# One decoder layer on one core: a new static order on five engines, without the unread products

## The edit

Almost all slots are new, with the order within each operation's list kept, and the list of the unread products is empty. The code that reads the plan is the same. The diff is cut to the lists that act up to the first expert products.

```diff
-    "states": (226, 309, 408, 548, 686, 697, 868, 878),
-    "out_product": (235, 334, 458, 572, 693, 784, 874, 965),
+    "states": (223, 236, 424, 472, 684, 697, 795, 886),
+    "out_product": (231, 319, 461, 575, 693, 791, 881, 974),
...
-    "scans": (293, 403, 518, 644, 740, 831, 923, 1012),
-    "bounce": (301, 412, 523, 649, 745, 834, 928, 1018),
+    "scans": (288, 393, 524, 657, 748, 839, 928, 1019),
+    "bounce": (295, 400, 529, 662, 751, 843, 933, 1024),
...
-    "pv": (359, 487, 597, 707, 807, 900, 988, 1068),
-    "h_n": (365, 494, 605, 718, 814, 906, 995, 1074),
+    "pv": (352, 490, 600, 721, 812, 903, 985, 1073),
+    "h_n": (374, 498, 609, 726, 818, 910, 1000, 1079),
...
-    "l1": (463, 475, 482, 501, 506, 517, 529, 531, 543, 555, 561, 574, 584, 587, 591, 607, 630, 633, 647, 648, 655,
+    "l1": (468, 471, 499, 501, 514, 516, 525, 530, 551, 553, 561, 577, 582, 592, 610, 612, 631, 642, 645, 655, 661,
...
-    "values": (123, 131, 139, 289, 338, 450, 457, 462),
-    "load_ctx": (2, 3, 63, 67, 132, 140, 160, 355),
-    "w_hi": (174, 85, 197),
-    "w_lo": (300, 294, 333),
+    "values": (20, 89, 265, 268, 330, 405, 440, 467),
+    "load_ctx": (0, 1, 3, 44, 49, 237, 269, 273),
+    "w_hi": (338, 247, 365),
+    "w_lo": (351, 345, 370),
...
-    "step_mm": (0, 13, 20, 28, 36, 43, 54, 62, 69, 76, 82, 88, 95, 102, 110, 118, 124, 133, 141, 146, 154, 162,
-        171, 177, 181, 188, 194, 200, 204, 210, 214, 220, 240, 253, 264, 297, 308, 328, 356, 367, 373, 378, 386,
+    "step_mm": (0, 14, 22, 30, 37, 45, 56, 65, 72, 78, 84, 91, 100, 109, 117, 122, 128, 134, 140, 149, 156, 164,
+        170, 176, 180, 186, 191, 196, 201, 207, 212, 217, 243, 254, 289, 307, 314, 327, 346, 356, 363, 372, 395,
...
-    "fill": (364, 60, 227, 135, 388, 73, 246, 332, 185, 155, 256, 8, 357, 262, 395, 321, 22, 398, 242, 252, 10,
-        254, 158, 354, 182, 248, 347, 218, 221, 324),
+    "fill": (),
```

More of the change, by code:

```diff
@@ L31 @@
 PLAN = {
[L32 to L46, removed]
[3 rows of a table removed]
-    "base_a": (None, 64, 119, 178, 238, 368, 448, 495),
-    "ctx_copy": (163, 285, 316, 455, 209, 232, 384, 429),
-    "ctx_gates": (195, 310, 326, 470, 230, 280, 415, 433),
@@ L53 @@
-    "ctx_gates_out": (213, 317, 329, 476, 231, 284, 421, 441),
-    "residual_base": (233, 327, 418, 445, 612, 681, 873, 961),
-    "states": (226, 309, 408, 548, 686, 697, 868, 878),
-    "out_product": (235, 334, 458, 572, 693, 784, 874, 965),
[7 rows of a table removed]
[L64 to L72, removed]
-    "scans": (293, 403, 518, 644, 740, 831, 923, 1012),
-    "bounce": (301, 412, 523, 649, 745, 834, 928, 1018),
-    "a_cols": (305, 425, 545, 663, 751, 855, 933, 1024),
-    "a_cols_out": (307, 428, 550, 670, 753, 859, 953, 1027),
-    "mask": (319, 435, 559, 673, 757, 862, 954, 1031),
@@ L78 @@
-    "arg": (336, 460, 567, 684, 773, 871, 964, 1047),
-    "qk": (339, 404, 521, 642, 772, 866, 976, 1053),
-    "decay_exp": (341, 466, 571, 690, 775, 875, 969, 1050),
[3 rows of a table removed]
-    "h_n": (365, 494, 605, 718, 814, 906, 995, 1074),
[L85 to L89, removed]
[7 rows of a table removed]
@@ L97 @@
-    "route": (443, 570, 678, 774, 863, 955, 1049, 1112),
[10 rows of a table removed]
-    "relu": (471, 481, 497, 513, 522, 524, 533, 539, 552, 563, 573, 579, 588, 598, 614, 622, 636, 640, 650, 653,
[9 rows of a table removed]
[L118 to L123, removed]
@@ L124 @@
-    "ctx_turn": (37, 83, 129, 205, 260, 302, 322, 391),
-    "value_means": (12, 34, 116, 193, 269, 320, 323, 396),
-    "values": (123, 131, 139, 289, 338, 450, 457, 462),
-    "load_ctx": (2, 3, 63, 67, 132, 140, 160, 355),
-    "w_hi": (174, 85, 197),
-    "w_lo": (300, 294, 333),
[L130 to L133, removed]
-    "step_mm": (0, 13, 20, 28, 36, 43, 54, 62, 69, 76, 82, 88, 95, 102, 110, 118, 124, 133, 141, 146, 154, 162,
-        171, 177, 181, 188, 194, 200, 204, 210, 214, 220, 240, 253, 264, 297, 308, 328, 356, 367, 373, 378, 386,
-        402, 420, 430, 437, 444, 453, 461, 474, 498, 516, 535, 544, 553, 560, 594, 603, 618, 625, 639, 662, 667),
@@ L137 @@
-    "step_th": (9, 15, 23, 31, 38, 47, 58, 65, 72, 78, 84, 90, 97, 106, 112, 120, 127, 136, 142, 148, 156, 167,
-        173, 179, 183, 190, 196, 202, 206, 211, 216, 222, 243, 255, 267, 303, 311, 331, 358, 369, 375, 381, 389,
-        411, 422, 432, 440, 447, 456, 464, 479, 502, 520, 538, 546, 556, 566, 600, 606, 621, 628, 645, 664, 669),
-    "step_w": (11, 16, 25, 33, 40, 49, 61, 66, 74, 79, 87, 93, 100, 108, 115, 122, 128, 138, 144, 150, 159, 169,
-        176, 180, 186, 191, 198, 203, 208, 212, 219, 225, 249, 257, 274, 306, 313, 335, 360, 371, 376, 383, 394,
-        416, 427, 434, 442, 451, 459, 468, 493, 510, 526, 541, 549, 557, 577, 601, 610, 623, 631, 657, 666, 671),
@@ L143 @@
-    "ctx_evac": (42, 91, 143, 217, 272, 312, 325, 409),
-    "rest_turn": (104,),
-    "rest_out": (125,),
-    "load_small": (4,),
-    "load_group": (5, 30, 318, 343, 532, 580, 701, 792),
-    "load_rows": (137, 0, 46, 6, 26),
-    "load_w1": (51, 1),
-    "load_w2": (351, 166),
-    "fill": (364, 60, 227, 135, 388, 73, 246, 332, 185, 155, 256, 8, 357, 262, 395, 321, 22, 398, 242, 252, 10,
-        254, 158, 354, 182, 248, 347, 218, 221, 324),
+    "load_chunk": (None, None, 6, 21, 67, 99, 138, 233),
@@ new lines @@
+    "prep_stats0": (None, None, 18, 43, 93, 124, 211, 250),
+    "prep_stats1": (None, None, 23, 51, 98, 132, 218, 253),
+    "prep_aggr": (None, None, 29, 58, 102, 139, 225, 320),
+    "prep_rstd": (None, None, 34, 62, 106, 142, 256, 323),
+    "prep_norm0": (None, None, 46, 71, 121, 185, 278, 337),
+    "prep_norm1": (None, None, 54, 77, 127, 222, 280, 357),
+    "prep_turn": (None, 15, 64, 94, 135, 228, 282, 381),
+    "prep_xt": (None, 19, 69, 98, 144, 232, 285, 387),
+    "prep_inp0": (None, 32, 73, 104, 165, 244, 290, 394),
@@ new lines @@
+    "prep_inp1": (None, 35, 79, 129, 167, 248, 291, 397),
+    "prep_inp_out": (None, 40, 87, 133, 174, 255, 296, 399),
+    "prep_gate0": (None, 47, 96, 141, 181, 262, 316, 409),
+    "prep_gate1": (None, 52, 101, 145, 183, 287, 382, 413),
+    "prep_gate_out": (None, 55, 107, 160, 204, 299, 396, 454),
[3 rows of a table added]
+    "base_a": (None, 66, 123, 177, 234, 335, 452, 523),
+    "ctx_copy": (90, 284, 303, 465, 216, 272, 371, 412),
+    "ctx_gates": (198, 298, 312, 474, 220, 279, 403, 443),
+    "ctx_gates_out": (206, 301, 315, 481, 226, 281, 408, 446),
@@ new lines @@
+    "residual_base": (229, 271, 378, 505, 691, 712, 731, 915),
+    "states": (223, 236, 424, 472, 684, 697, 795, 886),
+    "out_product": (231, 319, 461, 575, 693, 791, 881, 974),
[7 rows of a table added]
+    "q_turn": (266, 358, 496, 608, 725, 817, 909, 1001),
+    "q_out": (267, 362, 500, 611, 728, 820, 912, 1003),
+    "q_heads0": (297, 368, 515, 630, 742, 825, 925, 1015),
+    "q_heads1": (305, 402, 534, 632, 755, 854, 935, 1028),
+    "gates": (270, 367, 503, 620, 730, 823, 914, 1004),
+    "gates_bias": (274, 373, 509, 626, 736, 828, 918, 1007),
@@ new lines @@
+    "softplus": (276, 376, 511, 640, 738, 830, 920, 1009),
+    "log_sigmoid": (283, 384, 521, 650, 741, 833, 924, 1014),
+    "rows": (286, 390, 522, 654, 745, 836, 926, 1017),
+    "scans": (288, 393, 524, 657, 748, 839, 928, 1019),
+    "bounce": (295, 400, 529, 662, 751, 843, 933, 1024),
+    "a_cols": (306, 414, 550, 671, 760, 850, 936, 1027),
+    "a_cols_out": (308, 415, 562, 675, 763, 853, 947, 1035),
+    "mask": (311, 418, 563, 678, 766, 856, 948, 1037),
+    "arg": (325, 433, 574, 692, 781, 870, 957, 1052),
@@ new lines @@
+    "qk": (322, 423, 537, 658, 779, 865, 952, 1057),
+    "decay_exp": (332, 463, 580, 694, 783, 879, 961, 1061),
[3 rows of a table added]
+    "h_n": (374, 498, 609, 726, 818, 910, 1000, 1079),
+    "h_square": (383, 506, 617, 733, 826, 916, 1005, 1082),
+    "h_var": (388, 513, 618, 737, 829, 919, 1008, 1085),
+    "h_rstd": (392, 517, 623, 740, 832, 923, 1012, 1088),
+    "h_y": (406, 531, 641, 753, 845, 939, 1026, 1096),
+    "h_out": (411, 535, 643, 757, 847, 940, 1029, 1098),
[7 rows of a table added]
+    "route": (448, 558, 669, 782, 877, 965, 1060, 1118),
[10 rows of a table added]
@@ new lines @@
+    "relu": (473, 475, 502, 504, 519, 527, 539, 541, 555, 560, 568, 586, 603, 606, 614, 628, 636, 646, 651, 660,
[9 rows of a table added]
+    "y_out": (601, 703, 792, 883, 977, 1059, 1126, 1170),
+    "y_turn": (634, 709, 800, 890, 983, 1062, 1145, 1171),
+    "o": (639, 713, 805, 895, 987, 1067, 1148, 1172),
+    "store": (676, 715, 809, 944, 1036, 1070, 1150, 1173),
+    "x3_rest": (457, 570, 688, 788, 875, 971, 1058, 1124),
+    "e1_rest": (493, 602, 723, 815, 907, 995, 1075, 1133),
+    "ctx_turn": (42, 75, 110, 224, 241, 292, 333, 391),
@@ new lines @@
+    "value_means": (13, 83, 147, 190, 264, 317, 361, 459),
+    "values": (20, 89, 265, 268, 330, 405, 440, 467),
+    "load_ctx": (0, 1, 3, 44, 49, 237, 269, 273),
+    "w_hi": (338, 247, 365),
+    "w_lo": (351, 345, 370),
```

(22 more changed lines are left out.)

## What the kernel has to compute

```python
x = x + attn(layernorm(x))               # a gated recurrence over the positions
x = x + xattn(layernorm(x), ctx, ctx)    # an mLSTM cell, 4 heads of 32, gates and decay
x = x + ffn(layernorm(x))                # two routed experts (top 1) and a shared one, 512 wide

def attn(x):
    inp = x @ W_in.T + b_in
    gate = sigmoid(inp @ W_gate.T + b_gate)
    u = inp @ B.T
    def step(state, t):                  # 64 steps, one after the other
        s = tanh(state @ A.T + u_t)
        s = gate_t * s + (1.0 - gate_t) * inp_t
        return (s, s)
    return scan(step) @ W_out.T + b_out

def xattn(q, k, v):
    log_D = causal sums of log_sigmoid(fg) + ig
    C = (q @ k.T / sqrt(DH)) * exp(log_D - max(log_D))
    h = C / (max(|sum(C)|, exp(-max)) + EPS) @ v
    return layernorm(h) * (1 + out_w)

def ffn(x):
    e = argmax(x @ gate_w.T)             # expert of each token
    return relu(x @ w1[e] + b1) @ w2[e] + b2 terms + relu(x @ sw1 + sb1) @ sw2 + sb2
```

## The kernel as it stood

| | before |
|---|---|
| median of 3 runs | 358.97 us (357.42 to 358.99) |
| profiled execution, its time | 356.87 us |
| its span in the trace | 354.6 us |
| TensorE busy | 311.8 us (88%) |
| VectorE busy | 249.1 us (70%) |
| ScalarE busy | 153.7 us (43%) |
| GpSimd busy | 147.7 us (42%) |

### Profiler output for the unedited kernel

One profiled execution on the slowest core, in us unless ns is written; L12 is line 12 of the kernel. 1 busy time (PEld: TensorE's weight loads), 2 busy tenths in 40 slices (PEclk: granted clock), 3 DMA queues, 4 the chain that ended last, 5 costly groups with the idle time before them and its releaser, 6 DMA issues. The chain is left out here.

```text
span 354.6 us, 6079 instructions
## 1 busy us (share of the span) xinstructions
PE 311.8 (88%) x2060; PEld 224.2 (63%) x2060; DVE 249.1 (70%) x732; ACT 153.7 (43%) x322; POOL 147.7 (42%) x146
## 2 busy tenths in 40 slices
PE   2999897937996698989988999998999899999994
PEld 1777776737785585657755656764765676665661
DVE  3567448886788998688869788669968877846101
ACT  2545341720272137345654554542544344444541
POOL 3544105571155516515453471457365156062200
PEclk9999899965997599999999999999999999999999
DMA  3761501031302000401120020320102003000002
GB/s 91 193 192 50 168 2 31 3 71 18 91 1 61 1 2 0 92 2 32 30 60 8 25 62 0 91 59 3 31 3 59 3 0 92 16 16 1 1 0 59
DMA packets 24240, 15.22 MB, mean 43 GB/s; under 512 B 2809, under 2 KB 21778, under 8 KB 24210
## 3 DMA queue, kind: packets, MB, share of 16 engines
q1 hardware_dynamic: 24210, 14.84, 16.0%
HBM read 12.67 MB, written 2.16 MB: 42 GB/s over the span
## 5 line engine op out<-in xcount | busy, mean ns | idle before, releaser
L904 PE MATMUL ps_l<-hid,w_sb 128*128 128x512 f32 x192 | 94.1, 599 | 0.0
L693 ACT ACTIVATE hid<-ps_l,bias_cols 128x512 f32<-128x512 f32 x96 | 65.1, 685 | 53.4 <-PE ps_l L895 45.2
L893 PE MATMUL ps_l<-x_hi,w_hi 128*128 128x512 f32 x96 | 55.1, 574 | 0.0
L904 PEld LDWEIGHTS ps_l<-hid,w_sb 128*128 128x128 f32 x192 | 34.1, 189 | 19.2 <-issue 12.5
L622 ACT ACTIVATE th<-ps_pre 128x64 f32<-128x64 f32 x64 | 14.3, 223 | 59.5 <-PE ps_pre L818 58.3
L895 PE MATMUL ps_l<-x_hi,w_lo 128*128 128x512 f32 x96 | 37.9, 394 | 0.0
L894 PE MATMUL ps_l<-x_lo,w_hi 128*128 128x512 f32 x96 | 37.7, 393 | 0.0
L1093 DVE SCALAR_TENSOR_TENSOR neg_tg<-neg_tg,th 128x64 f32<-128x64 f32 x64 | 19.9, 311 | 22.3 <-ACT th L622 21.7
L818 PEld LDWEIGHTS ps_pre<-neg_tg,a_neg 128*128 128x128 f32 x126 | 22.9, 206 | 16.3 <-DVE neg_tg L1093 13.5
L818 PE MATMUL ps_pre<-neg_tg,a_neg 128*128 128x64 f32 x126 | 25.5, 287 | 7.0 <-DVE neg_tg L1093 6.2
L484 POOL TENSOR_SCALAR var_g<-mv_g 128x4 f32<-128x4 f32 x16 | 3.4, 211 | 64.6 <-DVE mv_g L1056 64.4
(11 more groups left out here) (176 smaller groups left out, 636.7 us busy)
## 6 DMA issues: line engine op xcount, KB each, us to landing
arg<-row_scratch SPq DMA_DIRECT2D x16, 256.0 KB, 4.0
x_tb<-in_x SPq DMA_DIRECT2D x16, 128.0 KB, 2.9
ctx_nat<-in_ctx SPq DMA_DIRECT2D x8, 256.0 KB, 3.4
x_g<-in_x SPq DMA_DIRECT2D x32, 64.0 KB, 2.6
out_x<-x SPq DMA_DIRECT2D x32, 64.0 KB, 1.8
w_nat<-in_L_ffn_w SPq DMA_DIRECT2D x1, 512.0 KB, 5.4
w_sb<-in_L_ffn_w SPq DMA_DIRECT2D x1, 512.0 KB, 4.3
w_nat<-in_L_ffn_sw SPq DMA_DIRECT2D x1, 256.0 KB, 3.9
```

What stands on the lines that cost most here:

```text
L693: act.activation(hid[:, m % 3, :], ps_l1[k % 2][:], ACT.Relu, bias=bias_cols[:, k:k + 1]).then_inc(hid_ready, 1)
L893: pe.matmul(ps_l1[k % 2][:], w1_hi[:, e, col:col + P], x3_hi[:, e, :], start=True, stop=False)
L904: pe.matmul(ps_l2[:], w2_sb[:, k, :], hid[:, n % 3, :], start=(k == 0), stop=(k == NK - 1)).then_inc(l2_done, 1)
```

## A guess before measuring

The prediction took TensorE to set the end from the first expert product on, leaving only the start of the expert products to move: 359 - 9 (removed products) + 6 (lower clock) = 356 us, range 347 to 367.

## Timing with the edit

The kernel now needs 4.3% less time.

The changed kernel takes 343.22 us, the median of 4 runs (342.58 to 347.87), where the kernel before takes 358.35 us in the runs beside it. The ratio is 0.9574, with a 95% interval from 0.9537 to 0.961: 4.3% faster. The profiled execution took 342.97 us, and its span is 341.2 us, 13.4 us less than the span before.

A forecast was written before the change was run, and what follows sets the result against it.

The forecast's parts named there:

- That TensorE sets the end from the first expert product on: Behind the first expert product: TensorE busy 39.80 of 40 us from 280 to 320 us, so few idle microseconds to win.
- the 9 us of gain: Ahead of the first expert product: a third of 20.0 us removed products plus half of 4.7 us idle, 9 us saved.
- the 6 us of loss: Ahead of the first expert product: fewer products lower the granted clock, half of the added time on the path, 6 us.
- The first expert product some 3 us earlier: Start of the expert products, at 125.8 us before: net of saved products and lower clock, 3 us earlier.
- The unread products, a gain of 9 us less 6 us for the clock: Ahead of the first expert product: removing unread products saves 9 us, the lower clock costs 6 us.
- The way to the other side: Recurrence to expert products: clock drops to half, expert products start some 8 us later, 367 us; chance of slower 0.37.

## Looking back

### Why the prediction was wrong

The prediction was 356 us, 3 us less than before, in a range of 347 to 367 us; the changed kernel took 343.22 us, about 15 us less. The main cause of the outcome is the new order behind the first expert product, which the prediction took for a stretch with nothing to win. With the old order, unread products included, up to the first expert product and the new order only from there, the kernel took 346.44 us, 0.9668 (0.9631 to 0.9706) of the time before; with the new order only ahead of it, without the unread products, 356.72 us, 0.9945 (0.9902 to 0.9988). The two ratios multiply to 0.961, near the changed kernel's 0.9574. By the times, the order behind that product is worth some 12 to 13 us and everything ahead of it 2 to 3.4 us; in the two traces it is 8.8 and 4.6 us.

- **That TensorE sets the end from the first expert product on, so that the new order can win there only a few idle microseconds: the step that failed.** The first half of it held: TensorE is 95% busy behind the first expert product (212.22 of 223.00 us). But the idle time there was 10.8 us, and the change took 6.5 of it, with 2.3 us of busy time; the sum had no term for this. It was read from one stretch, 280 to 320 us, in which TensorE is busy 39.80 of 40 us. In the 40 us just ahead of that, from 240 to 280 us, it is busy only 36.23 us. An idle share of 5% on the engine that sets the end, 10.8 us, was more than the 9 us of gain or the 6 us of loss that the forecast weighed.
- **What the idle time was.** 7.9 of the 10.8 us were four waits behind the normalisation and routing of a group on VectorE. There VectorE's instruction of 0.29 us took up to 2.08 us, ending just behind a long GpSimd operation, three in a row. In the changed kernel no routing instruction takes over 0.293 us, and TensorE's longest wait behind the first expert product is 1.2 us. With GpSimd held back at these places in the kernel before, the time fell to 352.99 us, 0.9859 of it; with GpSimd kept busy there in the changed kernel, it rose to 356.48 us, back to the time before. So the time moves with the collision in both directions, but neither run changes the collision alone. Holding back gave 1.4%, where the new order from the first expert product on gave 3.3%; in the trace with GpSimd held back its own states came later, TensorE waited 3.44 us for them once, and the stretch behind the first expert product was no shorter than before. With GpSimd kept busy, TensorE waited 7.3 us for the held normalisation, and 1.01 us for GpSimd's delayed states. How much of the gain is the collision, and how much is what other work the new order lets TensorE do meanwhile, is not separated.
- **The first expert product some 3 us earlier: about right.** It started 4.6 us earlier, 121.2 in place of 125.8 us, in one profiled execution of each; two other kernels with the new order up to that product started it at 123.1 and 123.3 us, so the 4.6 us are uncertain by some 2 us. By the times, what changed ahead of that product was worth 2 to 3.4 us. That this is near the forecast is in part luck, as the next point shows.
- **The unread products, a gain of 9 us less 6 us for the clock: right in kind, but it depends on the order.** Taken out of the old order alone they gave nothing (358.45 us, 1.0009), where the forecast had 3 us: in the profiled execution the clock up to the first expert product fell from 0.86 to 0.78, the mean of stretches at the two levels of 1.2 and 2.4 GHz, and TensorE was busy 98.07 us with 60 instructions less, where it had been busy 99.00. In the new order their removal gave 1.4% (347.83 us with them, 343.22 without), the clock falling from 0.89 to 0.82 and the busy time from 99.96 to 93.80 us. The Trainium skill says in "TensorE: Matmul & The Clock Gate", section "What's actually happening", that the throttled clock is the default and activity releases it; these two pairs agree in direction.
- **The way to the other side, a clock at half and a start 8 us later, did not come.** The nearest to it was the old order without the products, whose first expert product came 3.4 us later (129.2 us) in its profiled execution, with no change of the median time beyond its interval.

What stays open: 2.3 us of TensorE's busy time behind the first expert product, for the same instructions at the same clock. 1.4 us of it is in the first pass of the expert products, whose mean fell from 574 to 560 ns; no run took this apart. How much of the idle time would go if only the collisions went, with GpSimd's other work on time, no run shows either.

### What to carry to other kernels

When one engine sets the end, add up its idle time over the whole of that stretch, and read what ends each wait, before saying that an order can win nothing: here TensorE was idle for 5% of that stretch, most of it in four waits, and the 6.5 us that the order took out of it were more than the change gained ahead of it. A VectorE instruction whose longest time is many times its median is a sign of a collision; look at what GpSimd runs at that moment, and place GpSimd's long operations where VectorE's work is not on the chain to the busiest engine. They need not all go: the changed kernel still has VectorE instructions of 2.38 and 2.18 us, whose medians are 0.69 and 0.42, and TensorE waits nowhere longer than 1.2 us behind its first expert product. Products that nobody reads, put in to hold the clock, have to be tried with the order that they stand in: the same 30, each between the same two steps of the recurrence, were worth nothing in one order and cost 1.4% in the other.

### What the runs showed that was not expected

- Some of VectorE's instructions on SBUF were held up by GpSimd for whole operations: in the kernel before the update of the recurrence took 190 to 1797 ns, the routing 278 to 2081 ns. Others were not: of VectorE's 64 statistics of the groups in the changed kernel 28 started beside one of GpSimd's operations of 512 or more elements, and all 64 took 268 to 296 ns. Nor was its product that reads PSUM (`h_n`, 691 to 693 ns in the kernel before), which started beside one in 5 of 8 cases.
- VectorE loses to several GpSimd operations in a row: it got one instruction through for each of them, so that four instructions of 1.1 us together took 5.3 us in the kernel before, at 182 us.
- GpSimd pays too. In the kernel before with its mask held back, its states operation took 2.93 us at 187 us, where its median is 1.99; it started while an addition of VectorE was running that itself took 2.27 us in place of 1.22.
- Taking 20.0 us of products out of the old order lowered TensorE's busy time up to the first expert product by 0.9 us only, in an execution near the upper end of that kernel's ten times.
